# The second attention's keys: contexts loaded in the stage before, the first one split by other engines, its bias added last

**Trace summary.** The page is one execution under the profiler, slowest core; times in us unless marked ns, Lnnn a source line. Parts: engine busy times, 40 slices in busy tenths (PEclk is TensorE's granted clock), DMA queues, the critical chain, the costliest instruction groups (busy, mean ns, idle before and its releaser), DMA issues. The chain is left out here.

```text
span 1149.7 us, 23987 instructions
## 1 busy us (share of the span) xinstructions
PE 978.8 (85%) x8372; PEld 632.1 (55%) x8372; DVE 803.3 (70%) x1245; ACT 717.6 (62%) x1188; POOL 546.9 (48%) x607
## 2 busy tenths in 40 slices
PE   3799972999999999577369999999999997679994
PEld 2355551789999998456213333333333334468993
DVE  5222236668888877588988998898889832647875
ACT  3477734137777751367349888898889885316760
POOL 5477744400000014533257888788878885450005
PEclk9899986999999999799559999999999999889997
DMA  5776683337787741100000000000000000155883
GB/s 199 199 186 183 180 246 121 129 95 222 222 231 222 226 143 55 55 19 1 1 1 1 2 1 1 2 2 2 1 1 3 1 2 3 54 185 159 269 257 110
DMA packets 81917, 114.72 MB, mean 100 GB/s; under 512 B 9520, under 2 KB 52144, under 8 KB 81456
## 3 DMA queue, kind: packets, MB, share of 16 engines
q1 hardware_dynamic: 78192, 105.30, 31.0%
q0 software_dynamic: 3072, 8.39, 2.3%
q10 hardware_dynamic: 576, 0.01, 0.0%
HBM read 87.45 MB, written 26.21 MB: 99 GB/s over the span
## 5 line engine op out<-in xcount | busy, mean ns | idle before, releaser
L1821 ACT ACTIVATE exps<-score,k_scale 128x512 f32<-128x512 f32 x512 | 313.6, 687 | 35.6 <-PE score L1664 31.3
L1836 DVE TENSOR_REDUCE most_a<-look 128x2 f32<-128x1024 f32 x256 | 304.9, 1223 | 37.7 <-PE look L1627 29.3
L1793 POOL TENSOR_SCALAR rounded_a<-exps 128x1024 f16<-128x1024 f32 x172 | 179.7, 1045 | 47.6 <-ACT exps L1821 37.9
L1664 PE MATMUL score<-q_now_a,ki_stack 64*128 64x512 bf16 x512 | 160.2, 386 | 5.7 <-ACT exps L1821 5.7
L1627 PE MATMUL look<-k_stack,q_stack 64*128 64x512 bf16 x512 | 147.4, 404 | 14.0 <-DVE most_a L1836 9.5
L1676 PE MATMUL out<-exps,sum_col_a 128*32 128x256 f32 x2048 | 157.6, 387 | 0.6 <-ACT exps L1821 0.6
L1013 POOL DMA_INDIRECT xn_f<-expert_rows_out,place_f x16 | 15.9, 994 | 291.6 <-DMA expert_rows_out<-rows_out_f 287.4
L1176 DVE TENSOR_TENSOR weights_lo_f<-weights_raw_f,weights_hi_f 128x768 fp32r<-128x768 f32 x113 | 108.3, 958 | 0.1
L492 POOL TENSOR_SCALAR probs<-probs,exp_max_now,exp_min 128x1024 f32<-128x1024 f32 x64 | 80.0, 1259 | 41.9 <-ACT probs L642 41.9
L1793 POOL TENSOR_SCALAR rows<-exps 128x1024 f16<-128x1024 f32 x84 | 87.7, 1045 | 20.9 <-ACT exps L1821 16.2
L1664 PEld LDWEIGHTS score<-q_now_a,ki_stack 64*128 64x128 bf16 x512 | 37.9, 94 | 104.2 <-ACT exps L1821 70.3
(11 more groups left out here) (338 smaller groups left out, 2375.4 us busy)
## 6 DMA issues: line engine op xcount, KB each, us to landing
weights_raw_f<-in_gu_f SPq DMA_DIRECT2D x125, 256.0 KB, 2.9
weights_raw_f<-in_d_f SPq DMA_DIRECT2D x125, 128.0 KB, 3.2
keys<-flat_k_halves SPq DMA_DIRECT2D x40, 256.0 KB, 4.7
rows_in_f<-expert_rows_in SPq DMA_DIRECT2D x34, 256.0 KB, 3.4
expert_rows_out<-rows_out_f SPq DMA_DIRECT2D x32, 256.0 KB, 3.4
flat_k_halves<-flat_k SPq DMA_DIRECT2D x20, 256.0 KB, 2.6
queries<-flat_q_halves SPq DMA_DIRECT2D x80, 64.0 KB, 2.4
expert_rows_in<-blank_o SPq DMA_DIRECT2D x1, 4608.0 KB, 15.5
```

What stands on the lines that cost most here:

```text
L1664: pe.matmul(score[n % SCORES][:, :], sh.ki_stack[rows, group % PAIRS, c * P:(c + 1) * P], q_now[group % 2][rows, :], start=True, stop=True ...
L1793: pool.tensor_scalar(rounded[step % ROUNDED][:, :, :], exps[step % EXPS][:, :, :], 1.0, -SHIFT if step // 2 % 2 else SHIFT, ALU.mult, ALU. ...
L1821: act.activation(exps[step % EXPS][:, h, :], score[(2 * step + h) % SCORES][:, :], ACT.Exp, scale=sh.k_scale[:, c, 2 * (group % PAIRS) + h ...
L1836: dve.tensor_reduce(most[n // UNITS % 2][:, n % UNITS // KT, :, n % KT], look[bank_of["look", n]][:, :, :], AX.X, ALU.max).then_inc(look_r ...
```

**Starting point.**

| what | value |
|---|---|
| time, median of 3 runs | 1150.52 us (1148.48 to 1151.69) |
| profiled execution: its time, its span | 1151.49 us, 1149.7 us |
| first instruction of the keys' block | 463.69 us |
| issue of the feed-forward's last row store | 421.41 us |
| first and last of the 16 gathers behind it, start | 424.44 and 444.83 us |
| first maximum over batch 0's keys (VectorE), start | 478.83 us |
| last VectorE instruction of the keys' block, start | 567.18 us |

**Computes.**

```python
x = x + _L0_ffn_ref(_layernorm(x, axis=-1), ...)
x = x + _L1_xattn_ref(_layernorm(x, axis=-1), ctx_2048, L1_xattn_Wq, L1_xattn_bq, L1_xattn_Wkv, L1_xattn_bkv, ...)

def _L1_xattn_ref(x, cond, Wq, bq, Wkv, bkv, Wp, bp):      # x (4, 256, 256), cond (4, 512, 256)
    H, hd = (16, 16)
    q = (x @ Wq + bq).reshape(1, B * N, H, hd)
    kv = (cond @ Wkv + bkv).reshape(1, -1, 2, H, hd)
    k, v = (kv[:, :, 0], kv[:, :, 1])
    ...
    k = _fq_sym(k, axis=-1)     # s = max|k| / 127 per key and head; k = round(k / s) * s
    ...
    attn = jnp.einsum('bhqd,bhkd->bhqk', q, k)
```

**Modification.** SyncE issues the loads of batches 0 and 1 at the end of the feed-forward's own transfers, into the two halves of `heads`, and waits there for both. `ctx_raw` becomes these two halves in turn, and `xn` moves to the upper half of `values`. Batch 0 is split by ScalarE (high, two copies of 128x512) and VectorE (low, two subtractions), ahead of their other work in the block; GpSimd splits the other three, and clears `v_int` after batch 1's split instead of batch 0's. In batch 0 the bias matmul comes behind each tile's six matmuls, and the wait for the bias stands behind the first tile's six.

```diff
@@ experts_block, end of SyncE's program
+                if ctx_early:
+                    for b in range(2):
+                        sp.dma_start(sh.heads[:, b * NT // 2:(b + 1) * NT // 2, :]....rearrange(
+                            "p (c n) -> p c n", c=C), dram["ctx"][b]).then_inc(ctx_early, 16)
+                    sp.wait_ge(ctx_early, 32)
@@ keys_queries1_block
-        ctx_raw = room[:, 0, :].rearrange("p (c n) -> p c n", c=C)
+        ctx_raw = [sh.heads[:, b * NT // 2:(b + 1) * NT // 2, :]....rearrange(
+            "p (c n) -> p c n", c=C) for b in range(2)]
-        rstd, xn, minus_mean = sb("rstd", [P, NT]), sh.heads, sb("minus_mean", [P, NT])
+        rstd, xn, minus_mean = sb("rstd", [P, NT]), sh.values[:, NK - NT:NK, :], sb("minus_mean", [P, NT])
@@ SyncE
-                with sp.Fori(0, BATCH) as b:
-                    sp.wait_ge(ctx_split, b + 1)
-                    sp.dma_start(ctx_raw[:, :, :], dram["ctx"][b]).then_inc(ctx_in, 16)
+                for b in range(2, BATCH):
+                    sp.wait_ge(ctx_split, b - 1)
+                    sp.wait_ge(ctx_in, 16 * b)
+                    sp.dma_start(ctx_raw[b % 2], dram["ctx"][b]).then_inc(ctx_in, 16)
@@ GpSimd
-                for batch in range(BATCH):
+                for batch in range(1, BATCH):
                     pool.wait_ge(ctx_in, 16 * batch + 16)
                     pool.wait_ge(kv_done, KT * batch + 1)
...
-                    if batch:
-                        inverse_parts(batch - 1)
-                    else:
+                    if batch == 1:
                         pool.memset(sh.v_int[:, :, :, HD:], 0.0).then_inc(stage_set, 1)
+                    inverse_parts(batch - 1)
@@ TensorE, project(batch)
-                    for kt in range(KT):
-                        add_bias(kv[:, kt, :], D, 3 * D)
+                    if not first:
+                        for kt in range(KT):
+                            add_bias(kv[:, kt, :], D, 3 * D)
                     for kt in range(KT):
                         rows = slice(kt * P, (kt + 1) * P)
...
+                        last = three_pass(pe, kv[:, kt, :], lambda c: (ctx_hi[:, c, rows], ctx_lo[:, c, rows]),
+                                          lambda c: weight(sh, "kv1", c), start=first, stop=not first, check=False)
+                        if first and kt == 0:
+                            pe.wait_ge(bias_set, 4)
+                        if first:
+                            last = add_bias(kv[:, kt, :], D, 3 * D, start=False, stop=True)
+                        last.then_inc(kv_done, 1)
...
-                pe.wait_ge(bias_set, 4)
                 project(0)
@@ ScalarE, first
+                act.wait_ge(ctx_in, 16)
+                for c in range(C):
+                    act.activation(ctx_hi[:, c, :], ctx_raw[0][:, c, :], ACT.Copy).then_inc(ctx_hi_done, 1)
                 act.activation(ones[:, :], sh.ident[0:2, :], ACT.Copy, bias=1.0, scale=0.0).then_inc(bias_set, 1)
@@ VectorE, first
+                for c in range(C):
+                    dve.wait_ge(ctx_hi_done, c + 1)
+                    last = dve.tensor_tensor(ctx_lo[:, c, :], ctx_raw[0][:, c, :], ctx_hi[:, c, :].bitcast(F32), ALU.subtract)
+                last.then_inc(ctx_split, 1)
                 norm_dve(dve, step, sh, 3, sh.x, stats, aggr, rstd)
```

More of the change, by code:

```diff
@@ L873, in split_first, with experts_block @@
         pool.wait_ge(self.first_step, 2 * steps)
-def experts_block(nc, sh, dram, sem, own, tag_n, router, out=None):
+def experts_block(nc, sh, dram, sem, own, tag_n, router, out=None, ctx_early=None):
     ffn = own.ffn
@@ L985, in _ @@
                              rows_out[(TILES - 1) % G][:, :, :]).then_inc(rows_stored[(TILES - 1) % G], 16)
+                if ctx_early:
+                    for b in range(2):
+                        sp.dma_start(sh.heads[:, b * NT // 2:(b + 1) * NT // 2, :].rearrange("p t d -> p (t d)").rearrange(
+                            "p (c n) -> p c n", c=C), dram["ctx"][b]).then_inc(ctx_early, 16)
+                    sp.wait_ge(ctx_early, 32)
                 for i in range(G):
@@ L1283, in keys_queries1_block @@
         ctx_hi, ctx_lo = sb("ctx_hi", [P, C, KEYS], F32R), sb("ctx_lo", [P, C, KEYS], F32R)
+        ctx_raw = [sh.heads[:, b * NT // 2:(b + 1) * NT // 2, :].rearrange("p t d -> p (t d)").rearrange(
+            "p (c n) -> p c n", c=C) for b in range(2)]
         room = sh.q_stack[:, :, :].rearrange("p a n -> p (a n)").bitcast(F32).rearrange("p (i n) -> p i n", i=4)
-        ctx_raw = room[:, 0, :].rearrange("p (c n) -> p c n", c=C)
         keys, scaled, parts = (room[:, i, :].rearrange("p (h d) -> p h d", d=HD) for i in range(1, 4))
@@ L1303, in keys_queries1_block @@
         q_bank = kv[:, :, :].rearrange("p k (h d) -> p (k h) d", d=HD)
-        ctx_in, ctx_hi_done, ctx_split = sem("ctx_in_k1"), sem("ctx_hi_k1"), sem("ctx_split_k1")
+        ctx_in, ctx_hi_done, ctx_split = sh.ctx_in, sem("ctx_hi_k1"), sem("ctx_split_k1")
         kv_done, kv_read, dve_step = sem("kv_done"), sem("kv_read"), sem("dve_step_k1")
@@ L1336, in inverse_parts @@
                                        ALU.subtract).then_inc(parts_set, 1)
-                pool.sem_inc(ctx_split, 1)
                 pool.sem_inc(parts_set, 4)
@@ L1342, in _ @@
                 pool.wait_ge(stage_set, 2)
-                for batch in range(BATCH):
+                for batch in range(1, BATCH):
                     pool.wait_ge(ctx_in, 16 * batch + 16)
                     pool.wait_ge(kv_done, KT * batch + 1)
-                    pool.tensor_scalar(ctx_hi[:, :, :], ctx_raw[:, :, :], 1.0, 0.0, ALU.mult,
+                    pool.tensor_scalar(ctx_hi[:, :, :], ctx_raw[batch % 2], 1.0, 0.0, ALU.mult,
                                        ALU.add).then_inc(ctx_hi_done, 1)
-                    pool.wait_ge(ctx_hi_done, batch + 1)
-                    pool.tensor_tensor(ctx_lo[:, :, :], ctx_raw[:, :, :], ctx_hi[:, :, :].bitcast(F32),
+                    pool.wait_ge(ctx_hi_done, batch + C)
+                    pool.tensor_tensor(ctx_lo[:, :, :], ctx_raw[batch % 2], ctx_hi[:, :, :].bitcast(F32),
                                        ALU.subtract).then_inc(ctx_split, 1)
-                    if batch:
-                        inverse_parts(batch - 1)
-                    else:
+                    if batch == 1:
                         pool.memset(sh.v_int[:, :, :, HD:], 0.0).then_inc(stage_set, 1)
+                    inverse_parts(batch - 1)
                 inverse_parts(BATCH - 1)
@@ L1373, in _, with add_bias @@
                 pe.sem_inc(turned, 1)
-                def add_bias(out, lo, hi, start=True):
-                    pe.matmul(out, ones[:, :], bias_parts[:, lo:hi], start=start, stop=False, skip_group_check=True)
+                def add_bias(out, lo, hi, start=True, stop=False):
+                    return pe.matmul(out, ones[:, :], bias_parts[:, lo:hi], start=start, stop=stop, skip_group_check=True)
                 def project(batch):
-                    pe.wait_ge(ctx_split, batch + 2)
+                    first = isinstance(batch, int)
+                    pe.wait_ge(ctx_split, batch + 1)
                     pe.wait_ge(kv_read, 2 * batch + 2)
-                    for kt in range(KT):
-                        add_bias(kv[:, kt, :], D, 3 * D)
+                    if not first:
+                        for kt in range(KT):
+                            add_bias(kv[:, kt, :], D, 3 * D)
                     for kt in range(KT):
                         rows = slice(kt * P, (kt + 1) * P)
-                        three_pass(pe, kv[:, kt, :], lambda c: (ctx_hi[:, c, rows], ctx_lo[:, c, rows]),
-                                   lambda c: weight(sh, "kv1", c), start=False, stop=True, check=False).then_inc(kv_done, 1)
+                        last = three_pass(pe, kv[:, kt, :], lambda c: (ctx_hi[:, c, rows], ctx_lo[:, c, rows]),
[5 more added lines that the diff above has]
+                        last.then_inc(kv_done, 1)
                 def project_queries():
@@ L1457, in _ @@
                                        ACT.Copy).then_inc(stacked, 1)
-                act.wait_ge(ctx_split, BATCH + 1)
+                act.wait_ge(ctx_split, BATCH)
                 for n in range(QTURNS):
@@ L1524, in _ @@
                 dve.wait_ge(ints_staged, BATCH + 1)
-                dve.wait_ge(ctx_split, BATCH + 1)
+                dve.wait_ge(ctx_split, BATCH)
                 for half in range(2):
@@ L1895, in build_program @@
         sh.places = [sem(n) for n in ("rank_read", "placed", "tiles_known")]
-        sh.mean_ready = sem("mean_ready")
+        sh.mean_ready, sh.ctx_in = sem("mean_ready"), sem("ctx_in_k1")
         sh.projected = sem("out_done"), sem("row_added")
@@ L1918, in build_program @@
             experts = Experts(nc, first, sem, FFN0)
-            experts_block(nc, sh, dram, sem, experts, "n1", "r0")
+            experts_block(nc, sh, dram, sem, experts, "n1", "r0", ctx_early=sh.ctx_in)
```

**Forecast.** The prediction took TensorE's wait for the split and bias, then VectorE's chain from the second maximum, to bound the keys' block. Its sum was 1150.5 - 1.5 = 1149.0 us, range 1146.3 to 1151.5.

**Outcome.** Run time went up by 0.52%.

The changed kernel takes 1155.54 us (median of 9 runs, 1153.77 to 1158.36), the kernel before 1149.34 us beside it (9 runs). The ratio is 1.0052, 95% interval 1.0038 to 1.0067: slower by 6 us. The profiled execution has a span of 1156.2 us, against 1149.7.

The account below looks back on a forecast made before the run.

Parts of the forecast that it names:

- The split of the first batch: Start of the keys' block: a ScalarE copy (about 0.6 us) and two subtractions of 0.69 make the context's split ready near 465.8.
- The bias would then end the next wait: Keys' block, batch 0: VectorE's norm begins 1.9 us later, so the bias's last piece moves from 470.4 to near 472.3.
- The early loads fall into slack: Before the keys' block: the early 1 MB of loads costs nothing, as gathered rows are first mixed many us after their gathers.
- The 22 matmuls behind the wait: TensorE, batch 0: 22 of 28 matmuls stand behind the bias and end about 1 to 3 us earlier; 1.5 us taken.
- a clock that rises some 6 us after 472.3 at the latest: TensorE, batch 0: the first 7 us ran at 1.2 GHz before; rising as late after 472.3 gives about 1 us.
- My 480.1: VectorE, keys' block: the second maximum moves from 481.6 to about 480.1 us.
- The later clearing of v_int falls into slack: GpSimd, keys' block: moving the 3.5 us clearing later costs the kernel nothing.
- My rival: Keys' block: the moved clearing delays the first turn of the keys by more than the gain, about 1153 us; slower 0.05.
- Everything behind the second maximum shifts along: Rest of the keys' block: VectorE's chain of own work moves earlier with the second maximum, by 1.5 us.

**Why the prediction was wrong.**

The measured outcome is a loss of 6 us, ratio 1.0052, and it has two causes, both inside the keys' block. The larger, by the ratios, is TensorE's clock: TensorE does batch 0's first tile early, then waits 3 us for the bias, and then has a bias matmul behind each tile. In the trace of the changed kernel it ran at 1.2 GHz from 466 to 495 us, and again from 503 to 516 us. With twelve filler matmuls in its idle time and nothing else changed, the kernel took 1148.46 us, a ratio of 0.9984 instead of 1.0052. The other cause is the clearing of v_int, which GpSimd now does while VectorE rounds the first batch's keys: that step took 3.27 us instead of 0.69. With the clearing alone moved to an idle time of GpSimd the kernel took 1151.27 us, ratio 1.0013; 2.6 us of that gain are the step itself, and most of the rest is a higher clock around batch 2, which the moved clearing need not have caused. With the clearing moved and the four bias matmuls put together behind the first tile, it took 1145.71 us, ratio 0.9956. The idea of the change was worth more than I gave it; two details of its order took back more than that.

Step by step:

- The split of the first batch would be ready near 465.8 us, by two copies of ScalarE and two subtractions of VectorE. Right: the first matmul came at 465.99 us.
- The bias would then end the next wait, near 472.3 us, because VectorE's norm begins later. Right: 471.85 us, and TensorE waited 3 us for it.
- The early loads fall into slack. Right: the sixteen gathers of the feed-forward took 20.2 us from the first to the last, against 20.4, and the block began 0.3 us later, within what it varies from run to run.
- The 22 matmuls behind the wait would end 1 to 3 us sooner than the old 28 did, with a clock that rises some 6 us after 472.3 at the latest. That is about 7.5 us for the 22. This step failed. I had priced the bias matmul as if it cost the same between the tiles as in a group, and the clock as if a delay seen once were its rule. They took 11.5 us: 1.02 us for each bias in between at 1.2 GHz instead of 0.5 in a group, and no rise at all. The second maximum over batch 0's keys came at 483.54 us, not 480.1. With the four bias matmuls together behind the first tile, and a pause of 3.8 or 3.0 us ahead of them, it came 16.0 us after the block's start in one trace and 16.3 in another. My 480.1 stands for 16.4 us, so the term was right for that order of the matmuls and not for the one in the diff.
- The later clearing of v_int falls into slack. This step failed too. My rival was that it delays the first turn of the keys. It did not: GpSimd's last piece for that turn was done at 494.3 us, and the turn began at 500.18, behind work of VectorE. What I had not looked at was what VectorE does meanwhile. The trace of the kernel before had the warning:

```profile
551.71 1.79 POOL L1366 MEMSET q_stage<- 128x2048 bf16 x1
552.16 1.90 DVE L1544 CAST q_stage<-heads 128x1024 bf16<-128x1024 f32 x1
...
564.93 0.69 DVE L1544 CAST q_stage<-heads 128x1024 bf16<-128x1024 f32 x1
```

While GpSimd cleared q_stage, a cast of VectorE took 1.90 us that takes 0.69 us otherwise, and it ended 0.56 us after the clearing. The rounding step did the same in all five traces in which it met the clearing of v_int: it took 3.25 to 3.28 us and ended 0.54 to 0.55 us after the clearing, as if it had waited for its end. The Trainium skill, GPSIMD Engine Reference, section 8 (Key points), says that GpSimd shares its SBUF interfaces with VectorE and names the VectorE instructions that suffer: those in a two-port mode, or with two inputs from SBUF. The traces agree that the two engines hinder each other. The rounding step, SBUF to SBUF with one input, went from 0.69 to 3.27 us, while the copy out of PSUM kept its 1.21 us; in which mode the step runs they do not show. A step with two inputs from SBUF that had begun 0.2 us before a clearing kept its 1.23 us (timeline of the kernel after; so in four more traces); whether its inputs or its earlier start spared it is not shown:

```profile
561.61 1.23 DVE L1563 TENSOR_TENSOR q_stage<-heads,q_stage 128x1024 bf16<-128x1024 f32 x1
561.79 1.80 POOL L1371 MEMSET q_stage<- 128x2048 bf16 x1
```

- Everything behind the second maximum shifts along. Wrong: from batch 1's rounding to batch 2's it took 18.05 us instead of 13.01, since TensorE did batch 2's projection at 1.2 GHz up to 516 us and VectorE waited 3.4 and 2.2 us for it.

The Trainium skill, TensorE: Matmul & The Clock Gate, section "What's actually happening", has two levels of the clock, 1.2 and 2.4 GHz, and the lower as TensorE's default, which activity releases. The trace agrees in the two levels, 0.43 and 0.23 us from start to start; but it also shows TensorE counted busy from 471.9 to 487 us, with bias matmuls and transposes in it, and still at 1.2 GHz.

What stays open is the exact condition. Neither the pause alone nor the interleaving alone held the clock down in a trace. With the pause and the four bias matmuls together it rose at 476 us, and at 474.6 us where the clearing was moved as well; with interleaved biases and no early tile it rose at 474.7 us. With the fillers it was up before the bias came, and fell at 471.7 us. These are single traces, and they differ by more than the edits: where the clock rose at 476 us the early tile had begun at 2.4 GHz, and where it rose at 474.6 us it ran at 1.2.

The second stretch at 1.2 GHz, 503 to 516 us, is in the trace of the changed kernel alone. In the traces of the six variants the clock is down there for 3 to 7 us, or not at all, and from batch 1's rounding to batch 2's they take 13.4 to 15.0 us. So some 3 us of the 5.0 us lost there hang on this one stretch. Whether the other runs of the changed kernel have it is not shown. Their mean clock (0.925 to 0.931) does not decide it: with the clearing moved the mean was as low, 0.927 to 0.932, and the trace had no such stretch.

**What to carry to other kernels.**

When work is moved ahead of a wait on TensorE, look at the clock that the rest will run at, and leave the part behind the wait in one stretch: putting all four bias matmuls behind all 24 others made the kernel 4 us faster than before (ratio 0.9964), while spreading them made it 6 us slower. Before a GpSimd instruction is moved into its idle time, look at what VectorE does in that time: a clearing of 3.5 us cost VectorE nothing beside its waits and its copy out of PSUM, and 2.6 us beside a one-input step from SBUF to SBUF. One trace is not enough to read a stage's clock from: where it rises differed by microseconds between traces of nearly the same code. The mean clock of all runs tells whether the clock was lower at all, but not where.

**What was unexpected of the hardware.**

- A bias matmul of two rows and 512 columns between full ones costs more than one in a group, and more than a full matmul of as many columns (0.43 us at 1.2 GHz): 1.02 us at 1.2 GHz (3.58 less six distances of 0.427) and 0.6 us at 2.4 GHz (2.01 less six of 0.23), against 0.5 and 0.3 us in a group of four.
- In the changed kernel's trace TensorE stayed at 1.2 GHz for 23 us after 471.9 while it was never idle for more than 1 us.
- A one-input step of VectorE from SBUF to SBUF (0.69 us by itself) that began during a clearing by GpSimd ended 0.54 to 0.56 us after the clearing, eight times out of eight: five rounding steps and three casts. A two-input step that had begun 0.2 us before a clearing kept its 1.23 us, five times out of five.
- Adding matmuls whose result nobody reads made the changed kernel about 8 us faster by the ratios.
